# Shifts of the wide attentions on ScalarE instead of VectorE, in a kernel of four graph layers

**Trace summary.** The page is one execution under the profiler, slowest core; times in us unless marked ns, Lnnn a source line. Parts: engine busy times, 40 slices in busy tenths (PEclk is TensorE's granted clock), DMA queues, the critical chain, the costliest instruction groups (busy, mean ns, idle before and its releaser), DMA issues.

```text
span 3245.3 us, 46246 instructions
## 1 busy us (share of the span) xinstructions
PE 3162.3 (97%) x15136; PEld 2360.9 (73%) x15136; DVE 2135.0 (66%) x6818; ACT 2103.1 (65%) x3589; POOL 1677.6 (52%) x3832
## 2 busy tenths in 40 slices
PE   7899999999999999999999999999999999999998
PEld 5877677777776776868677676769677767777765
DVE  5686474767765675676757565848756767766565
ACT  6675457768856767867584575478648556785443
POOL 3157463653475465373636546723745645456562
PEclk9899999999999999999999999999999999999999
DMA  6000000010000000000000000010000000000000
GB/s 202 1 1 1 1 20 14 7 33 27 1 1 22 12 20 14 7 27 8 27 1 7 27 1 1 27 39 1 7 26 1 1 30 24 14 1 7 7 7 20
DMA packets 44163, 56.48 MB, mean 17 GB/s; under 512 B 4112, under 2 KB 33680, under 8 KB 43920
## 3 DMA queue, kind: packets, MB, share of 16 engines
q1 hardware_dynamic: 43920, 53.51, 5.1%
HBM read 45.11 MB, written 8.39 MB: 16 GB/s over the span
## 4 chain that ended last, share of the span: by engine, by line
PE 73%; POOL 9%; DVE 8%; ACT 7%; issue 2%; DMA 0%; SPq 0%; DVEq 0%; POOLq 0%; ACTq 0%
PE ring L879 62%; PE ring L874 9%; POOL norm_c L704 2%; DVE Z L1084 1%; POOL norm_c L706 1%; DVE stats L1062 1%; ACT Z L824 1%; DVE V L1094 1%; POOL norm_c L701 1%; POOL HX L753 1%; POOL HX L751 1%; POOL norm_c L702 1%; ACT L841 1%; POOL Z L730 1%; PE ring L899 1%
## 5 line engine op out<-in xcount | busy, mean ns | idle before, releaser
L879 PE MATMUL ring<-HX,Z 128*128 128x257 f32 x3072 | 699.9, 381 | 6.7 <-ACT Z L819 3.9
L879 PE MATMUL ring<-Z,FW 128*128 128x512 f32 x1536 | 691.6, 592 | 0.6 <-ACT G L841 0.6
L879 PEld LDWEIGHTS ring<-HX,Z 128*128 128x128 f32 x3072 | 574.9, 190 | 106.6 <-issue 13.2
L701 POOL TENSOR_TENSOR norm_c<-mv,c_eps 128x1 f32<-128x1 f32 x640 | 140.3, 219 | 965.8 <-DVE mv L1064 808.1
L778 ACT ACTIVATE G<-G,norm_c 128x256 f32<-128x256 f32 x384 | 230.2, 600 | 447.2 <-POOL norm_c L706 446.4
L879 PEld LDWEIGHTS ring<-Z,FW 128*128 128x128 f32 x1536 | 280.5, 190 | 281.2 <-issue 268.6
L704 POOL TENSOR_TENSOR norm_c<-norm_c,c_half 128x1 f32<-128x1 f32 x640 | 365.6, 571 | 0.0
L879 PE MATMUL ring<-FW,V 128*128 128x256 f32 x1536 | 362.9, 379 | 0.0
L730 POOL TENSOR_TENSOR Z<-Z,MT 128x512 f32<-128x512 f32 x256 | 293.2, 1174 | 126.9 <-ACT Z L812 126.7
L879 PEld LDWEIGHTS ring<-FW,V 128*128 128x128 f32 x1536 | 291.8, 190 | 39.7
L1154 DVE RECIPROCAL rden<-ring 128x1 f32<-128x1 f32 x640 | 103.2, 161 | 301.1 <-PE ring L879 292.9
(11 more groups left out here) (122 smaller groups left out, 6123.1 us busy)
## 6 DMA issues: line engine op xcount, KB each, us to landing
V<-in_adj SPq DMA_DIRECT2D x16, 1024.0 KB, 5.4
X<-in_x SPq DMA_DIRECT2D x64, 128.0 KB, 2.2
out<-G SPq DMA_DIRECT2D x64, 128.0 KB, 1.7
FW<-in_L_gnn_W SPq DMA_DIRECT2D x6, 1024.0 KB, 9.4
V<-in_L_gnn_W SPq DMA_DIRECT2D x16, 256.0 KB, 2.8
V<-in_L_gnn_attn SPq DMA_DIRECT2D x16, 256.0 KB, 3.1
W<-in_L_gnn_W SPq DMA_DIRECT2D x2, 512.0 KB, 7.4
s_row<-in_L_gnn_attn_w SPq DMA_DIRECT2D x6, 128.0 KB, 8.2
```

The source lines that it names most:

```text
L701: pool.tensor_tensor(c[:, 0, t:t + 1], mv[u][:, t, 1:2], c_eps[:, :], ALU.add).then_inc(s_pool, 1)
L879: ins = pe.matmul(b, left, right, start=(k == 0), stop=(k == len(lhs) - 1))
```

**Old kernel.**

| what | us |
|---|---|
| median of 3 runs | 3249.88 (3241.65 to 3253.11) |
| profiled execution, its own time | 3247.05 |
| its span in the profile | 3245.3 |
| TensorE busy (PE) | 3162.3 (97%) |
| weight loads of TensorE (PEld) | 2360.9 (73%) |
| VectorE busy (DVE) | 2135.0 (66%) |
| ScalarE busy (ACT) | 2103.1 (65%) |
| GpSimd busy (POOL) | 1677.6 (52%) |

**Computes.**

```python
def attention(a, b, mask, values):            # for one head
    e = leaky_relu(a[:, None] + b[None, :], 0.2)
    e = where(mask, e, -inf)
    return softmax(e) @ values
...
x = x + gat(adj, relu(layernorm(x)))          # 4 heads of 128, ELU, then 1 head of 256
x = x + transformer(relu(layernorm(x)), adj)  # 3 times: attention, layernorm, GELU MLP of 1024, layernorm
x = x + attend(relu(layernorm(x)), adj)       # 1 head of 256
x = x + elu(dot_attention(relu(layernorm(x)), adj))  # scores h A h^T
```

**Modification.** The shift of one tile of 128 queries becomes one ScalarE activation of one column, Prelu(maximum + bias), a step "bend" that stands behind each tile's maximum, scores and mask. The VectorE step "shift" of the wide attentions, an addition and a maximum over four columns, is gone. The transposes of mrow now wait for the last bend. The other attentions keep their shifts. All five strings of MERGES (SyncE, GpSimd, ScalarE, TensorE with its banks, VectorE) are new.

```diff
@@ wide_attention @@
             do("max", m, i)
             do("lift", m, i)
             do("veil", m, i)
-        do("shift", m)
+            do("bend", m, i)
         do("mrow", m)
@@ RESULTS @@
-    "ACT": {"maskT": ("maskT",), "norm": ("norm",), "turn": ("turn",), "values1": ("values1",), "lift": ("lift",),
+    "ACT": {"maskT": ("maskT",), "norm": ("norm",), "turn": ("turn",), "values1": ("values1",), "lift": ("lift",), "bend": ("bend",),
@@ MERGES: all strings @@
...
@@ ScalarE @@
+                elif name == "bend":
+                    m, t = n
+                    most, shift = (cols[u][:, m % 2, i, t:t + 1] for i in (0, 2))
+                    act.wait_ge(*by("DVE", "max", u, n, g))
+                    act.activation(shift, most, ACT.Prelu, bias=b_cols(u, m)[:, t:t + 1], alpha=SLOPE).then_inc(s_act, 1)
@@ TensorE @@
                 elif name == "mrow":
                     m = n[0]
-                    b = begin(by("DVE", "shift", u, n, g))
+                    b = begin(by("ACT", "bend", u, (m, T - 1), g))
@@ VectorE @@
-                elif name == "shift" and HEADS <= n[0] < DOTS:
-                    m = n[0]
-                    most, low, shift = (cols[u][:, m % 2, i, :] for i in range(3))
-                    dve.wait_ge(*by("DVE", "max", u, (m, T - 1), g))
-                    dve.tensor_tensor(low, most, b_cols(u, m), ALU.add).then_inc(s_dve, 1)
-                    dve.wait_ge(*by("DVE", name, u, n, g, "low"))
-                    dve.scalar_tensor_tensor(out=shift, in0=low, scalar=SLOPE, in1=low, op0=ALU.mult,
-                                             op1=ALU.max).then_inc(s_dve, 1)
```

More of the change, by code:

```diff
@@ L235 @@
 MERGES = {
[L236 to L289, removed]
-           "qvwjxsqduvuwbhucadvgjexsadwehfbcqduopfrcqlewxrvsqtuopjsilmsvwkxrlaxvuslpbavtupkqxgtrnkiptrgfcdaxbwuv"
-           "xaclrqkvrokpvtakjwveikxwuxtbivsgextjvkwmhlrvcompqljonkuxrwnkanlkmaxronmcjqnopenkjntwqurkndsrwimnkjwi"
-           "kxilebswpietvrkpmkqmpkmgdnhkmjngikebftxcoqejnklhgajncdejhwinktujohimvcjdwxvsqerqtorqtxvsugbqlxfsugba"
-           "dhfsheofhmrqdcgfhubalswvxtberqcgtnradspfbiucpnamawatrgqdbgchfedibwhfedbkixgdnbcxgabgdsgenigdghcmnodb"
-           "dapmvlbaghmlbgfbiefchorulanchgarmdfkxwqbtvukhgabvtkuhgqjvdsuwpafcbdughqdvkwptbexwifcdjmoipnstjepgvsa"
-           "jxmgfqbuaulukthgvrquthsvjmwtkfhagdbusfxqgmtxbvwtvqhgcutvbulxvmwxtviswrnwuwxacwrvweqvtxbwkmqvtxjgqsmn"
-           "lxjoasuvxoljaosunplragnkmplawrvsugravhcebvlofilexbnmacpjvgichdenwkxlunwkpljimnkgpdimnkpakjkodkmpikrw"
-           "inrdekoivmkbtoipoebpnapoepjpfkaholmjcvaohlubcnaghdbsunifgkivxtrmwafxsljqmnghsqgdrucnptqwrkufxdigjflg"
-           "fcehabdonkhirdhefcitafagjpktvgebigelgevgepkegbnwuwqthsfexgitchudcvwedaexfabctufwhabctfeoxarsdfegxibc"
-           "lfuwhasbfewhqcrtfwijexclvqghrufasoxjmlnkqxwrnulasvthqcxtgxrexfiktoqklbexnoqkdruxnwacdrehbfqstamxrfst"
-           "qxbgvquvchruqfrtegrttkrxvulgxsxrindvxgvsvrpeqtnqwsrpedqosjifuptsegbflichuwdijgvmkplqwvrmkhqwfbdqechw"
-           "vrtuspuqosuqvrtposuavjlhwkuqnjlxwkmavjdopcuqvrwptkeavpkjixeolkfhbaeglkdnhjeglpfegadfekbhbgitbfkudbxw"
-           "mqhluotovioelkjhnaoelbhfagmdcbpnolmcrpkdipfebdikpofibdfsgdajfgmkblfbgubfgikbdhbmvhcaljhlncagcgbhlfis"
-           "wbhfboshnlbhqusvbwlqpmspnjdwmapcfojmpdaknwruxkqdvwrmpklafgepkrdcqngxdukojidfpclewjivcptejionkxurtqwn"
-           "spveqwcxvuqwsxfrtruarwcrxfrleaospfrmqsbadgsvxrqedgcvxqmlgsfxqsbxmtagxtuxdpkmpnriwtjsunhgsuqrknhwqusw"
-           "bvsvthavwvrklehqwjnstxwamkrfdhgbesavctxbuqnkwlpruqnkwdhbeigvsdhjminkordpekqvrtgxcxuqnxuirtgcnpmgijlc"
-           "fheablagkbaobafhbaelcgcfxrcamlwvhbiselonpbqjcukblovcjdochaenjlwspefbtocmpfbcnagvaedaxrdgfdeqcdxbcwuq"
-           "lpgeajgcfglpufbsfgpbfdibedgvakbuhdgfirehlwvirclupgfablkmponablspgvijlpaegchfjieoshnmipnbwsedhbkioqek"
-           "daokokvxsvwjupktapnsipgmlciminipjglkunihjodcmnqrxwmvtqjkmpbgfdqkmhbgfthibgfkmpljgnicoujvikopluvjicuo"
-           "ptvrqsuosxlushusvjqwtxmkfrqurgutpnuqkjuolhonalonkjehiloenkbhadgengcjegchalnbeglchinjmolcopalopnjmcal"
-           "opfjmcadghfjhefhefkidgbhendgabkplmafojkpdaojcplojplmninkojnon"),
@@ L311 @@
-    "DVE": ("0011111000022222010000000111111100020000211121112000000000111111222211100111000002222220000002220000"
-           "0022200002220002220022220220121122211112222211122222000002012211111120200021111120000000000001111000"
-           "0102200002220002222000002222222222211111211221212222212111112222222211111100011110100001000011001000"
-           "0001011111110000000022222222222222222222222222222000000000000000000000000000001111111100000000000000"
-           "0100110010200112011010111122200002122112020010202000111122222220002020000022022020222000000000000000"
-           "0000000110000001112200000011100000001110010211110100000220111100000022121002121121020002220121222222"
-           "2222000020220000000022222222000000001100000101000112211121222200222202000002211121221111122222121111"
-           "1000011110002022222221111111122222200022022220002202020202220022111121020020000022222211222221122121"
-           "1212112212211111112222212222111111122222222221111112202221112020011111102222011110021221221221211000"
-           "1111110111100001011000011111110000000111101222211112221121111111111111111111222112111212212120022220"
-           "0000022202202220000000000000002000022222220000000022222222200022200200222222220000000000000001011111"
-           "1100000000111100001100112120000001111000000222222000021210010000111110000000222000002220200202202222"
-           "2222200000222220000222110000000000001110000011100002211100100000022221111212221111221111111122222222"
-           "2202000000000002000002200002222200000000222222222222222222222211222111222111222222211112222211111212"
-           "2121200111111111022221211022221101101002222222222202002222202000022201101020220221221210100000001111"
-           "1111111111111111111100000101111100010111110001010100001101111120200010111100001222111110100110101011"
-           "2220101111222222222000000022220110212212212211110200111111111001101001111001001001112222211111100000"
-           "0001122200000022200000022220002000200000002222000222222220000000110000000000000001112000022222222020"
-           "0000000000222210200022022200002222120100222200100120212122222111111111111111112222222222220022000220"
-           "0022222202000000000000212221000000002222111222222222222222222222211222221211110022222221112221010002"
-           "0022111100022202110000101111000010000000022222222222222222222222222222222222222111111111111111111112"
-           "1111210021111222222221121112222121102022200000000020022022020002200000110000111110000000011111110000"
-           "0000000011010111101100000000111111110000000111011122111111000000111111000000222000001011000000011112"
-           "0002120000000112220001001110100020222212111122221100002022222200002111110000000000000011110100111100"
-           "0011111111111100000111101020221211122222121212121221222112222222222222222222222222200222220002200022"
-           "0002022000022220111010001110100100100102222121112221122211122212222221111111122222222222220022222200"
-           "0222222200000022200002202000200000000002222211122221111111122122212121222112211112222211111111222200"
-           "0002022222220000000000000000000000000000000111111111100000001111010101111000111011011110220000001011"
-           "1111122222222202000122221200002221112110000002200000022220000002200000001100010011000001000100010001"
-           "0111111100000000022100000000000111000001011010002222122101000000011111122211211221122211122221111111"
[L341 to L344, removed]
@@ new lines @@
+    "SP": ("0001111100222220100000000011111111122222222220100000001001111111122222222220000000000111111111122222"
+           "222220000000000111111111102000002000022222222111110200202022"),
+    "POOL": ("0001110110222220012000000000020000012222000022200002111122222111112221121012222000000011110000111100"
+           "0000002222222222221111111122121112222211111111000000000000000000001111111111111011110010100100000010"
+           "0000111111111112111112200000222222222021111122122222101111000011111000001111000022211220110211110022"
+           "0000222222222111111111111022222000011211000110000110000000021112222111112221121120222020111100002022"
+           "1102002202211000000000000000000001111111201000022221222111222212211222222110000001111121222222202222"
+           "0000222200000220000220100000001111222111112111212212112022210001110202220010000200000000222211211121"
+           "1101001100100011111001110000000000222220000002020222000022112121100011002121111222222111111110000011"
+           "0111111111111111222111112222120222200020222222200000000000000000211111000000010110101001122112202221"
+           "1110202101112222200002122111122111211122212222112212211011002212220000000000000000022222000020000000"
+           "0000001111100002011011111111222212111122222222022000022121211200200100000110100111012200002221211211"
```

(100 more changed lines are left out.)

**Estimate beforehand.** The prediction took TensorE to bound the kernel nearly everywhere. From 3249.9 us it took 7.4 us of direct gain and 4 us for shorter other waits and new orders, giving about 3239 us, between 3217 and 3260.

**After the run.** The kernel now needs 1.2% more time.

The changed kernel takes 3286.67 us (3285.79 to 3287.69), against 3246.30 us for the kernel before in the same runs: slower by 40.4 us, a ratio of 1.0123 with a 95% interval of 1.0101 to 1.0144. The profiled execution took 3287.69 us, its span is 3286.0 us.

A forecast was written before the change was run, and what follows sets the result against it.

The forecast's parts named there:

- TensorE bounds the kernel, so only its idle time can change: Whole run: TensorE busy 3162.25 of 3245.00 us; that work stays, so only part of 82.75 us idle can be won.
- An activation takes 0.183 us, 59 us in all: ScalarE: 320 new one-column activations, estimated from the two-column activation's 0.183 us average, add about 59 us.
- VectorE gets 132 us lighter: VectorE behind each wide attention's last maximum: two operations removed, 80 times each, medians 0.574 and 1.078 us, about 132 us.
- Both engines have a third of their time free, so neither becomes the limit: VectorE and ScalarE over the run: a third free, so about 59 us more on ScalarE makes neither the limit.
- The direct gain is at most the 7.4 us that TensorE waited for the pair: TensorE: the removed VectorE pair is the last thing waited for in 7.4 us, which caps the direct gain.
- The new orders close a little of the idle time, for 4 us together with the lighter VectorE: Other TensorE waits and the last stretch's 10.7 us idle: lighter VectorE and redrawn orders together win 4 us.
- The way to the other side: TensorE behind ScalarE 59 us fuller: 57 us scattered idle grows by a quarter, 3264 us; chance of slower overall 0.20.
- The local mechanism: Between last maximum and shift transposes: only the last activation stands there, 0.18 us for 1.65, if ScalarE is free.

**Why the prediction was wrong.**

**The main cause is the order of the work; the step is the smaller part.** The forecast was 3239 us, between 3217 and 3260 and so about 11 us faster; the change lost 40.4 us. With the shift step left out altogether, in both cases with the same instructions on all engines, the kernel took 3242.1 us in the old orders and 3279.5 in the new ones: 37.4 us. But the step isn't free either: in the old orders the four activations cost 18.1 us over the VectorE pair. All eight measured medians, from three rounds in which the kernel before took 3246.3, 3247.0 and 3246.3 us:

| shift step of the wide attentions | old orders, us | new orders, us | new - old |
|---|---|---|---|
| none | 3242.1 | 3279.5 | +37.4 |
| one activation of four columns | 3247.8 | 3278.4 | +30.6 |
| four activations of one column | 3264.4 | 3286.7 | +22.3 |
| VectorE pair | 3246.3 | 3332.4 | +86.1 |

There is no one price of the orders. By way of no step, leaving out the pair gives 4.1 us, the new orders take 37.4 and the four activations 7.2, 40.5 us in all. By way of the activations in the old orders, the step takes 18.1 us and the orders 22.3. Both sums close by themselves, so neither proves a split; what all four rows show is that the new orders lose, by 22.3 us with the very step that they came with, and by more with each of the others.

**Where the new orders lose.** Of the 28.8 us of idle time that TensorE has more in the changed kernel, 10.7 us lie at the end, where only two units work: the first unit ends 286 us before the end of the changed kernel, 193 us before the end of the old one. In that stretch both units can stand in a wide attention at once, and then TensorE has nothing to fill in. The costliest such place, in TensorE's timeline of the changed kernel (start us, duration us, tile and form, count, idle time before it and what ended it):

```profile
3114.30 1.04 PE L882 MATMUL ring<-ident,ab 128*128 128x128 f32 x8
...
3121.22 1.03 PE L887 MATMUL ring<-FW,Z 128*128 128x256 f32 x4
3122.08 0.60 PE L882 MATMUL ring<-ident,cols 128*128 128x128 f32 x4
3128.76 1.97 PE L882 MATMUL ring<-ident,ab 128*128 128x128 f32 x8 [6.08 <-DVE ab L1092]
3134.25 1.11 PE L882 MATMUL ring<-ident,cols 128*128 128x128 f32 x4 [3.52 <-ACT cols L821]
3135.16 10.88 PE L887 MATMUL ring<-HX,Z 128*128 128x257 f32 x40
...
3146.31 1.91 PE L887 MATMUL ring<-HX,Z 128*128 128x257 f32 x8
```

One unit's row of shifts goes out at 3122.08; the other's next rows wait 6.08 us for its scores, and its row of shifts 3.52 us more. In the kernel before, TensorE idles at most 1.8 us at a time between two matmuls of its last 193 us. The granted clock of the following stretches (the third number from the end; TensorE's busy time stands first) falls from the 2.4 GHz level towards half:

```profile
3115.00:3120.00 5.00, 5.00 (x27) 4.43 (x25) 4.94 (x15) 2.68 (x7) 3.71 (x7) 1.00 0.00 0
3120.00:3130.00 10.00, 3.92 (x21) 3.37 (x20) 8.15 (x21) 5.25 (x10) 9.61 (x18) 0.77 0.00 1
3130.00:3140.00 10.00, 6.48 (x21) 4.79 (x20) 6.69 (x16) 6.20 (x13) 5.51 (x5) 0.55 0.01 2
3140.00:3150.00 10.00, 10.00 (x50) 8.66 (x49) 6.49 (x21) 3.74 (x8) 5.43 (x23) 1.00 0.00 0
```

So one such place costs 9.6 us of idle time, and clock besides: behind the hole eight transposes take 1.97 us that took 1.04 at 3114.30, four take 1.11 where four took 0.60, and forty products 10.88 where five times the 1.91 us of eight make 9.55. That is about 3 us, an estimate from these rows; the part of the low clock that falls into idle time adds nothing. The Trainium skill, "TensorE: Matmul & The Clock Gate", section "What's actually happening", says that activity releases a throttle that is on by default; these rows agree, at 1.00 in dense work and 0.55 behind the hole. The kernel without any shift step has the same hole in the new orders:

```profile
3113.36 0.60 PE L869 MATMUL ring<-ident,cols 128*128 128x128 f32 x4
3120.03 1.97 PE L869 MATMUL ring<-ident,ab 128*128 128x128 f32 x8 [6.06 <-DVE ab L1079]
3124.89 1.11 PE L869 MATMUL ring<-ident,cols 128*128 128x128 f32 x4 [2.90 <-DVE cols L1089]
```

This place is read from the traces; no run took it out alone. The largest share of the added idle time, 12.5 us, lies from 560 to 960 us, where the changed kernel idles 17.3 us and the old one 4.7. Its waits there are spread over nine groups, the largest 3.4 us in total; why these orders have them stays open.

Point by point:

- *TensorE bounds the kernel, so only its idle time can change.* Right as far as it went. Its instructions are the same; idle time rose by 28.8 us, and its busy time by 12.2 us, which the prediction had held fixed. The mean granted clock fell from 0.994 to 0.992, which over these spans is worth at most about 7 us (an estimate: 0.008 of 3286.0 us less 0.006 of 3245.3); the rest of the 12.2 us stays open.
- *An activation takes 0.183 us, 59 us in all.* Mis-sized: it took 294 ns, 93.8 us in all. The 0.183 us came from a two-column copy out of PSUM without a bias column; the new activation reads SBUF and has one. The Trainium skill, "ScalarE: Activation LUTs", section "What ACT_TABLE_LOAD costs", gives about 280 ns and 0.833 ns for each column with a bias column, and 186 ns without one; 294 and 307 ns here for one and four columns, and 175 without a bias column, come within 25 ns of that.
- *VectorE gets 132 us lighter.* Over-sized: its busy time fell by 99.7 us. The 132 us are medians times 80; the two operations' total in the trace of the kernel before is 112.6 us, with means of 603 and 805 ns.
- *Both engines have a third of their time free, so neither becomes the limit.* This step failed. In the old orders the four activations made the kernel 22.2 us slower than no step, and one activation 5.6 us. ScalarE's mean load hides that TensorE waits, at many places by a microsecond, for what stands behind them in ScalarE's fixed order: for the narrow exponentials 11.0 us with the activations in the old orders and 7.7 us before, for GELU 8.5 and 5.2.
- *The direct gain is at most the 7.4 us that TensorE waited for the pair.* Right as a bound: without any step, the old orders gave 4.1 us. But the forecast took the whole bound as gain.
- *The new orders close a little of the idle time, for 4 us together with the lighter VectorE.* This is the step that failed most: the orders lost 37.4 us without a step, and 22.3 with the activations. A profile of the old orders has nothing in it that prices others. The way to the other side had been named: new orders that put TensorE behind a fuller ScalarE, a quarter more scattered idle time, 3264 us. Its reason, the load of ScalarE, is real and in the old orders nearly that large, but the loss of the new orders is there without a single new activation. That the activations in the old orders took 3264.4 us is chance: the way had other orders in mind and 59 us of activations, not 93.8.
- *The local mechanism,* a shorter way from the last maximum to the row, is real: with the activations in the old orders TensorE waited 2.0 us for the shifts, 7.4 us before. There it is outweighed by what waits behind them. In the new orders the pair made the kernel 45.8 us slower than the four activations, and TensorE waited 32.5 us for it, but these orders held no good place for the pair.

**What to carry to other kernels.**

Where fixed orders on all engines are drawn anew together with a step, measure the two apart: old step in new orders, new step in old orders, and no step in both. Here that took six runs and showed that a step worth about 4 us at best had come with orders that lose 37 without it. A small instruction on an engine with a third of its time free can still be paid by whatever stands behind it in that engine's fixed order, so count instructions there, not columns: in the old orders four activations of one column cost 22.2 us over no step, and one of four columns 5.6. In the new orders it was 7.2 us, and nothing that can be told from noise, so the price depends on the order too.

**What the runs showed of the hardware that was not expected.**

An activation with a bias column took 294 ns for one column and 307 ns for four: nearly all of it is fixed. The two removed VectorE operations on four columns had a shortest time of 0.130 and 0.161 us, but medians of 0.574 and 1.078 us. The trace of the kernel before shows what goes with the long ones. Every one of the 115 (of 160) that took 0.3 us or more ended 15 to 21 ns behind the end of a GpSimd operation that ran beside it, and the 23 beside which GpSimd ran nothing took 0.152 to 0.164 us. One pair, with the four GpSimd operations beside it (start us, duration us):

```profile
230.14 0.79 DVE L1117 TENSOR_TENSOR cols<-cols,ab 128x4 f32<-128x4 f32 x1
230.96 1.08 DVE L1119 SCALAR_TENSOR_TENSOR cols<-cols 128x4 f32<-128x4 f32 x1
...
228.64 4.50 POOL L730 TENSOR_TENSOR Z<-Z,MT 128x512 f32<-128x512 f32 x4
```

The Trainium skill, "SBUF — State Buffer", section "Who interferes with whom", says that a VectorE instruction with two SBUF inputs contends with a GpSimd instruction that reads SBUF. Both operations have two such inputs, and their ends in this trace agree with it.
